# Spill tiles of a routed expert layer: the expert's weights copied inside SBUF by GpSimd, with a new interleaving of two lanes

### What does this kernel compute?

```python
def _combine_weights(logits):
    vals, idx = jax.lax.top_k(logits, K)              # K = 2, E = 8
    w = jax.nn.softmax(vals, axis=-1)
    onehot = (idx[..., None] == jnp.arange(E)).astype(w.dtype)
    return jnp.sum(w[..., None] * onehot, axis=-2)

def _token_moe(h, gw, gb, w1, b1, w2, b2):
    cw = _combine_weights(h @ gw + gb)
    out = jnp.zeros_like(h)
    for e in range(E):                                # w1[e]: 128 x 512, w2[e]: 512 x 128
        out = out + _ffn(h, w1[e], b1[e], w2[e], b2[e]) * cw[..., e:e + 1]
    return out
```

### Which lines change?

The resident weights of the first layer's experts become one buffer with each expert's w1, w2 and b1 side by side, loaded in one transfer. The fetch of a spill tile's weights leaves SyncE's program; GpSimd reads the index and copies 128 x 1028 float32 from the resident buffer instead, with the same three destinations and the same conditions on their reuse. In GpSimd's program the seven copies of a batch entry stand behind its scatters and ahead of its gathers, each a step of its own. The bit strings of ORDER are new for all five engines.

```diff
-        w1 = sb("w1", [128, E, DFF])
-        b1 = sb("b1", [128, E, NB])
-        w2 = sb("w2", [128, E, NB, 128])
+        spread = sb("spread", [128, E, CHOSEN])
+        w1 = spread[:, :, 0:DFF]
+        w2 = spread[:, :, DFF:2 * DFF].rearrange("p e (c n) -> p e c n", c=NB)
+        b1 = spread[:, :, 2 * DFF:CHOSEN]
...
         def route_sync(sp, L, p):
 
-            def fetch(j):
-                if j >= FETCHED:
-                    sp.wait_ge(*p.at("down", TURNS.index((1, j - FETCHED)) + 1))
-                e = sp.value_load(L.over[0:1, j:j + 1], min_val=0, max_val=E - 1)
-                sp.dma_start(L.fetched[j % FETCHED], A["spread"][:, bass.ds(e, 1), :].rearrange("p a n -> p (a n)"))\
-                    .then_inc(L.sem(f"fetched{j % FETCHED}"), 16)
...
-            yield
-            sp.wait_ge(*p.at("tturned", 3))
-            fetch(2)
-            for what, n in ((fetch, 3), (fetch, 4), (keep, 0), (fetch, 5), (fetch, 6), (keep, 1), (keep, 2), (keep, 3)):
-                yield
-                what(n)
+            for k in range(4):
+                yield
+                keep(k)
...
                 if o:
-                    pe.wait_ge(*p.at(f"fetched{e % FETCHED}", 16 * (e // FETCHED + 1)))
+                    pe.wait_ge(*p.at("fetched", e + 1))
...
+            def fetch(j):
+                if j == 0:
+                    pool.wait_ge(*p.at("over", 1))
+                elif j == 2:
+                    pool.wait_ge(*p.at("tturned", 3))
+                elif j >= FETCHED:
+                    pool.wait_ge(*p.at("down", TURNS.index((1, j - FETCHED)) + 1))
+                e = pool.value_load(L.over[0:1, j:j + 1], min_val=0, max_val=E - 1)
+                nc.gpsimd.tensor_copy(L.fetched[j % FETCHED], spread[:, bass.ds(e, 1), :].rearrange("p a n -> p (a n)"))\
+                    .then_inc(L.sem("fetched"), 1)
...
+            for j in range(OVER):
+                yield
+                fetch(j)
...
-        experts = [(b2[:], A["b2"]), (b1[:], A["b1"]), (w1[:], A["w1"]), (w2[:], A["w2"])]
+        experts = [(b2[:], A["b2"]), (spread[:], A["spread"])]
```

More of the change, by code:

```diff
@@ L170 @@
     "M0": {**_MOE, "placed": 16, "padded": 1, "best": 1, "ranks": 1, "slots": 1, "over": 1, "moved": 2 * 16 * 2 * T, "tiles0": 16, "tiles1": 16, "tturned": 4,
-           "xt": 4, **{f"fetched{n}": 16 * len(range(n, OVER, FETCHED)) for n in range(FETCHED)}, "up": TILES,
+           "xt": 4, "fetched": OVER, "up": TILES,
            "hid": TILES, "down": TILES, "shared": 1, "ycopied": 4, "kept0": 64, "kept1": 64, "acc": 3, "filled": 1},
@@ L177 @@
 SHARED = {"placed": "cleared", "tiles0": "q_first", "tiles1": "q_rest", "kept0": "k_parked",
-          "kept1": "mstacked", "fetched0": "picked0", "fetched1": "picked1",
-          "fetched2": "k_edged", "padded": "staged", "best": "negmax", "ranks": "key", "slots": "values", "over": "maxed",
+          "kept1": "mstacked", "fetched": "pv", "padded": "staged", "best": "negmax", "ranks": "key", "slots": "values", "over": "maxed",
           "tturned": "mturned", "xt": "mrows", "shared": "y", "ycopied": "osb"}
@@ L187 @@
     "SP":
-    "2f8b16bc1fff4027e980a5b7e643da5028c7ff211701ff045c1fe8255b7e643ea501464",
+    "2872e943e000bfd416bf5b42826bfae60019fc7f8001ff505afd6d0a09afd73a",
     "PE":
[L190 to L193, removed]
@@ L194 @@
-    "00000001000703ffffdbbbfffffe7a69fc77ff60fcf1ffef3fc73fc71010002208000180000000188062dfb7dfedc0002700"
-    "039fffffffffb8ffffff181800e3ed871de7ff8f038ff03fc2910400020400000022011b7ebc0000",
+    "d0c3c27c3300033ccc318f1e1e00e002c01f00038f7f7fffffffd8a44022220c30680700ff73ffe0640c8603110c01800002"
+    "00044ffff7bddffffff81f1ff1fffb890000004700000038c4c986642383214c81f0147befffddf7fffefdffffebfb8ffe48"
+    "1208047fffec7fff000000000047000000e7e7ff1c1278e38707e0e07e3c81c03f9dfbfbfffff7fdffff90010733ff021021"
@@ L196 @@
+    "0000600c000000000fdefffff7f7ffbfeffffffd20004144011110d83f67ffc0c8190c231e33800c0058000002cffff7bddf"
+    "fffff81f1ff1fffb890000002380000038c4c98a642383214c81f0147befffddf7fffefdffffebfb8ffe481208047fffec7f"
+    "ff000000000008e000000e3132629908c1c0c700f80b1efbfff77fdffeffffffffffffd20483ffff",
     "ACT":
-    "f30336bff001fe0f7dbefc7c400002ef3eb6dd437fe00fdffffafc00fc17fffe000000fe0effd00003fffff01fbfcf820100"
-    "000000383fbffffbfffffffff80000000082ffff8000000ffff40000ffffff01fe7f9f08040000000083dc0dffcfa6007fff"
@@ L199 @@
-    "fff0400202002fbb7d4720403ffc001ffffff07ff200000107fffefe40001ffffffe03ffeff1f100400000000e0feffffeff"
-    "fffffffe0000000087fffe00000003fffd00003ffe03d3db65a7f9f0400800003077000",
+    "f30331400ffe01f082030383effffd260a3210bc801fe08400000c1ff9f00003fffffffc00017fffe000003f8060183dfeff"
+    "ffffcff07c0100004000000007ffffffff7d00007ffffff0000bffff0007f0b26666560183fbfff7fffc039800f00091ffc0"
+    "0007fbf7dfffe808c146b2007f829c0080001ffe7c0000ffffffff00004ffffc00000fe018060f7fbffffff3fc1f00400010"
@@ L201 @@
+    "00000001ffffffffdf40001ffffffc00013ffff000000fe060183dfefffffffffe20ff8",
     "POOL":
-    "43f1a9cb1ffa1abfffc7fffedb4c000fffe003fffff000404c8200000007ffffff8ffe03ed9f0003fff800fff1ffe0040400"
-    "0000007ea236c1f0bd0bffff8ffe760007ffff001fffffff000404c8200000007ffffff8ffe03ed98001ffc007f19f879ffe"
-    "000800800004",
+    "438e3638e003e2c000380012498fffc0007ff000e001ffbfb377bdfbffd1fc00d48001e003f0499fff800ffe03e1999cc003"
+    "ffeffffff601bd31f800f8b0000e00049263fff0001ffc0038007fefecddef7efff47f003520007800fc1099fff80007ff00"
@@ L205 @@
+    "0e001ffbfbffffffffa",
     "DVE":
[L206 to L209, removed]
+    "f0301fc05793805123bc000003fffffff80a972e1288064924924badbd478a1448d000000f5d17dfea7fffffe00061008d23"
+    "3002fffffff9e5eeda9ffe000000002d11b003fffeefbffffd606f2483800489000001e7ebe5edfffffc0c298882d2481925"
@@ L210 @@
+    "eb6f51e2851236800000febe17dfea7fffffe00061008d233002fffffff9e5eeda9ffe000000002688cc00bffffffe797b9b"
+    "ff923f8",
 }
@@ L1673, in route_sync @@
             yield
-            sp.wait_ge(*p.at("over", 1))
-            fetch(0)
-            yield
-            fetch(1)
-            yield
             sp.wait_ge(*p.at("moved", 16 * 2 * T))
@@ L2227, in lay_out @@
         "wup": np.transpose(np.concatenate([i["L0_ffn_W_up"], i["L0_ffn_b_up"][:, None]], 1), (1, 0, 2)),
-        "w1": w1[0], "w2": w2[0], "b1": b1[0],
         "chosen": fetched(w1[1], w2[1], b1[1]), "spread": fetched(w1[0], w2[0], b1[0]),
```

### Where does the old version spend its time?

How to read it: one execution, slowest core, us unless ns; L and a number is a source line. 1 busy time by engine, 2 the same in 40 slices (tenths; PEclk the granted TensorE clock), 3 DMA queues, 4 the chain that set the end, 5 groups by cost and what they waited for, 6 DMA issues and landing times.

```text
span 1249.4 us, 19931 instructions
## 1 busy us (share of the span) xinstructions
PE 1020.6 (82%) x7052; PEld 599.4 (48%) x7128; DVE 757.8 (61%) x1964; ACT 608.5 (49%) x1196; POOL 440.1 (35%) x828
## 2 busy tenths in 40 slices
PE   6967757887879798879798877788879898968996
PEld 4964322334335387634365431234434467924464
DVE  4564589876567531467536579995587712368443
ACT  2023438653346475346442536854526474624751
POOL 3041133224343626263313331125434435354421
PEclk9587969889889898989889977998989898979998
DMA  8113000012421245622112200012142136613011
GB/s 285 54 33 90 22 0 1 20 43 70 107 74 36 65 124 159 188 67 53 36 34 79 72 11 1 1 44 79 52 119 46 42 87 191 188 45 103 2 35 51
DMA packets 71562, 87.79 MB, mean 70 GB/s; under 512 B 18822, under 2 KB 59894, under 8 KB 70903
## 3 DMA queue, kind: packets, MB, share of 16 engines
q1 hardware_dynamic: 68550, 81.83, 23.1%
q0 software_dynamic: 2048, 4.20, 1.0%
q10 hardware_dynamic: 864, 0.48, 0.1%
HBM read 58.80 MB, written 28.86 MB: 70 GB/s over the span
## 4 chain that ended last, share of the span: by engine, by line
PE 52%; DVE 23%; issue 7%; POOL 6%; ACT 5%; DMA 5%; SPq 1%; another core or an unknown queue 0%; ACTq 0%; POOLq 0%; DVEq 0%
PE banks L1507 5%; PE banks L1744 5%; PE banks L1758 4%; DVE sb_rmax L1636 4%; PE banks L1495 4%; DVE sb_arena L1427 3%; PE banks L1482 3%; PE banks L1960 2%; DVE sb_arena L1422 2%; PE banks L516 2%; PE banks L992 2%; PE banks L652 2%; PE banks L723 2%; PE banks L982 2%; PE banks L1950 2%
## 5 line engine op out<-in xcount | busy, mean ns | idle before, releaser
L1636 DVE TENSOR_REDUCE sb_rmax<-banks 128x1 f32<-128x384 f32 (+3 forms) x352 | 208.3, 636 | 113.0 <-PE banks L1484 111.2
L1565 ACT ACTIVATE sb_arena<-banks 128x512 f32<-128x512 f32 x320 | 179.3, 596 | 146.4 <-PE banks L1495 139.1
L1594 POOL TENSOR_SCALAR_AFFINE_SELECT sb_arena<-sb_arena 128x256 f32<-128x256 f32 x256 | 99.8, 409 | 154.2 <-ACT sb_arena L1565 154.1
L1358 ACT ACTIVATE sb_arena<-banks,sb_negmax 128x512 f32<-128x512 f32 x192 | 115.6, 698 | 46.3 <-PE banks L1303 37.0
L1482 PE MATMUL banks<-sb_arena,sb_qs 128*128 128x384 bf16 (+3 forms) x488 | 122.2, 315 | 14.4 <-DVE sb_rmax L1636 4.8
L1495 PE MATMUL banks<-sb_qs,sb_arena 128*128 128x384 bf16 (+3 forms) x492 | 112.5, 312 | 26.1 <-DVE sb_rmax L1636 11.9
L506 POOL TENSOR_SCALAR sb_var<-sb_mv 128x4 f32<-128x4 f32 x40 | 13.3, 333 | 264.0 <-DVE sb_mv L491 263.9
L1071 ACT ACTIVATE sb_arena<-banks 77x512 f32<-77x512 f32 x128 | 71.7, 587 | 52.9 <-PE banks L983 41.2
L1507 PE MATMUL banks<-sb_arena,sb_values 128*9 128x256 f32 (+7 forms) x1024 | 95.0, 468 | 1.3 <-POOL sb_arena L1594 0.7
L1484 PE MATMUL banks<-sb_trib,sb_identb 128*128 128x128 bf16 (+2 forms) x352 | 89.9, 255 | 4.3 <-issue 1.4
L1427 DVE TENSOR_SCALAR sb_arena<-sb_arena,sb_bw 128x2048 f32<-128x2048 f32 x64 | 87.2, 1373 | 2.1 <-ACT sb_arena L1358 0.4
(11 more groups left out here) (338 smaller groups left out, 2199.3 us busy)
## 6 DMA issues: line engine op xcount, KB each, us to landing
sb_arena<-in_spread SPq DMA_DIRECT2D x28, 514.0 KB, 4.0
sb_qs<-q_scratch SPq DMA_DIRECT2D x32, 288.0 KB, 4.6
q_scratch<-sb_region SPq DMA_DIRECT2D x16, 384.0 KB, 2.6
sb_arena<-k_scratch SPq DMA_DIRECT2D x16, 288.0 KB, 6.6
sb_arena<-in_chosen SPq DMA_DIRECT2D x8, 514.0 KB, 3.6
sb_w<-in_w SPq DMA_DIRECT2D x2, 2048.0 KB
q_scratch<-sb_region SPq DMA_DIRECT2D x16, 256.0 KB, 2.2
y_scratch<-sb_region SPq DMA_DIRECT2D x28, 128.0 KB, 3.9
```

Source lines behind the costliest of these rows:

```text
L1358: i = nc.scalar.activation(L.dist[h % 3][:, kb, :], (b2_, b3)[h % 2], ACT.Abs, bias=L.zk[:, kb, h:h + 1])
L1565: nc.scalar.activation(L.probs[:, u % SLOTS, :], bank_of(SELF_ORDER, ring, ("key", u)), ACT.Exp)\
L1594: i = nc.gpsimd.affine_select(out=o, in_=o, pattern=[[0, 2], [1, 128]], compare_op=ALU.is_ge, fill=0.0, base=0, channel_multiplier=-1)
L1636: nc.vector.tensor_reduce(L.rmax[:, t, g * GROUP + h0:g * GROUP + h0 + nh], bank_of(SELF_ORDER, ring, ("max", step))[:, 0:nh * kl] .rearra ...
```

### How fast was the old version?

| | before |
|---|---|
| median of 3 runs | 1251.19 us |
| profiled execution: time, span | 1251.1 us, 1249.4 us |
| TensorE products busy | 1020.6 us (82%) |
| VectorE busy | 757.8 us (61%) |
| ScalarE busy | 608.5 us (49%) |
| GpSimd busy | 440.1 us (35%) |
| granted TensorE clock, mean | 0.896 of full speed |
| DMA moved | 87.79 MB, 70 GB/s over the span |
| chain that ended last | PE 52%, DVE 23%, issue 7%, POOL 6%, ACT 5%, DMA 5% |

### What was predicted before the run?

The prediction took TensorE to set the pace where the change acts, with removed fetches returning nothing by themselves and copies hidden. Some 6 us from a freer DMA queue gave 1251 - 6 = 1245 us, range 1220 to 1272.

### Faster or slower?

New time over old: 1.0243, so slower.

The changed kernel took 1281.66 us, the median of 4 runs (1276.27 to 1284.61), beside 1249.8 us for the kernel before on the same chip: a ratio of 1.0243, with a 95% interval of 1.0183 to 1.0303. It is about 32 us slower, and the interval leaves open whether by more or less than 2%. The prediction was 1245 us with a range of 1220 to 1272, so it had the wrong direction and the time lies outside its range.

What follows compares the result with a forecast made beforehand.

Steps and rivals of the forecast that it cites:

- The order of both lanes is made anew on all five engines: Whole program, both lanes: effect of the new order unreadable from the rows, given no size, widening the range both ways.
- TensorE sets the pace in the routed layer: Experts' pass of the first routed layer: products of 0.89 us nearly without gap, TensorE busy 20.00 of 20.00 us.
- the copies hide from it there: Routed layer: 28 GpSimd copies, 1.2 us each, 34 us in all, hidden by about 7 us between buffer release and use.
- Less DMA traffic would return 6 us: Sorted tiles' reload and results' store, bare on the chain: each about 0.7 us sooner, some 6 us over four passes.
- A copy that waits holds up the other lane in GpSimd's program order: Strongest rival, GpSimd's program: 28 copies costing 0.8 us each add 22 us, about 1273 us; slower by over 1%: 0.28.

### Why was the prediction wrong?

**The main cause is the new interleaving of the two lanes, not the copies.** With the weights still fetched from DRAM and only the order of the five engines' programs new, the kernel took 1287.56 us (ratio 1.0271, 1.0202 to 1.0341), as slow as the changed kernel's 1281.66. With the copies and the old order, two of the copies placed so that they hold up nobody, it took 1252.70 us beside 1250.52 before.

**The step that failed: "The order of both lanes is made anew on all five engines, and its effect can't be read from these rows; it widens the range both ways."** The order was counted as a term of zero, and 27 us of range above the prediction were meant to cover it and everything else. It was the largest term of the change: 22 us with the copies where the changed kernel has them (1281.66 - 1259.66), 33 us with two of them moved (1286.07 - 1252.70), 37 us with fetches (1287.56 - 1250.85). The order touched all 1250 us of the run, while the copies touch some 90 us of each lane's round. Rows of one stage could not size it.

**TensorE sets the pace in the routed layer, and the copies hide from it there: right.** After the change TensorE was busy 39.37 of 40 us between 440 and 480 us, and no row shows it waiting for a copy. A copy took 1.05 us where 1.2 was estimated; all 28 took 29.2 us where 34 were. With the old order the copies were not free, for another reason (the held-up masks, below).

**Less DMA traffic would return 6 us: not seen with the old order, open with the new.** Traffic fell from 87.79 to 73.05 MB. With the old order the copies were not faster than the fetches at either placement tried (1259.66 us beside 1250.85, and 1252.70 beside 1250.52): in the trace at 1252.70 us the reload of the sorted tiles in round 1, bare on the chain, took 3.98 us where it had taken 4.24, and the store of the results 5.50 where it had taken 5.54. With the new order the four such transfers on the chain, first with fetches and then with copies, were these (start, length, what):

```profile
485.84 5.90 DMA sb_arena<-tile_scratch
527.26 6.16 DMA y_scratch<-sb_region
1079.23 4.61 DMA sb_arena<-tile_scratch
1122.35 5.57 DMA y_scratch<-sb_region
```

```profile
487.31 4.20 DMA sb_arena<-tile_scratch
528.16 3.97 DMA y_scratch<-sb_region
1074.77 4.07 DMA sb_arena<-tile_scratch
1115.37 3.70 DMA y_scratch<-sb_region
```

Together they are 6.3 us shorter with copies, about what was predicted, and the kernel took 1281.66 us where it took 1287.56 with fetches. But the intervals of the two ratios overlap (1.0183 to 1.0303 and 1.0202 to 1.0341), so a gain of the whole kernel is not shown.

**A copy that waits holds up the other lane in GpSimd's program order: a real mechanism, but not the one that decided.** With the old order and the copies put where the changed kernel has them, a copy waiting for TensorE's transposes stood ahead of the other lane's last two masks. TensorE idled 2.53 us, its granted clock was then 0.67 over 5.2 us (full speed before; 0.50, the lower of its two levels, from 448 to 451 us), and a later copy kept the other lane's norm until 459.98 us, where it had come at 452.21 before. That kernel took 1259.66 us; moving just two copies per routed layer gave 1252.70. So the mechanism was worth 7 us there, not the 22 at which the prediction priced it as its strongest rival. In the changed kernel the same move gave nothing (1286.07 us). That the rival's total of 1273 us lies nearer to the measured 1281.66 than the forecast does is luck.

**Where the new order loses it.** Up to the middle of the run with the old order and then with the new, and the other way round, the kernel took 1268.27 and 1267.41 us, beside 1259.66 with the old order throughout: each half alone costs 8 to 9 us, with whatever the join of the two orders costs in it. In a stretch between the leading lane's two routed layers (from 661 us to the second of them), in which no weights are copied or fetched for spill tiles, the new order needed 336.3 us (335.6 with fetches) for the 546 VectorE instructions that took 316.3 before. Part of it is that the products took longer: with the 1.4% of matmuls that the records before lack there made up for by the number of weight loads, TensorE's busy time over the stretch goes from 263.5 us (259.85 x 1722 / 1698) to 277.0 (277.30 x 1729 / 1731), at a mean granted clock of 0.89 where it was 0.91; the rest is idle time (52.8 to 59.3 us). With fetches in the new order the granted clock of the stretch was 0.91, as before, and the stretch was as long: TensorE was busy 270.4 us (266.95 x 1729 / 1707) and idle 65.2. So the loss does not hang on a lower clock.

One difference of the stages is plain in the traces: before, the two lanes' bump attentions (a sublayer that keeps VectorE busy) overlapped for 46 us in round 2 (784.3 to 830.2), and after for 25 us (796.1 to 821.5); then the lane behind finished its own until 875.4 us, and TensorE was busy 12.01 of the next 18.1 us at a granted clock of 0.69. Before, TensorE had a gap of that size too, at 0.88, from 891.5 to 911.7 us. The rows, before and then after (stretch and its length; busy time of TensorE, its weight loads, VectorE, ScalarE and GpSimd with the number of instructions; granted clock, DMA share, GB/s):

```profile
784.30:830.20 45.90, 35.81 (x228) 10.16 (x230) 43.68 (x70) 37.34 (x63) 4.70 (x4) 0.96 0.00 1
891.50:911.70 20.20, 14.16 (x85) 8.11 (x83) 10.77 (x34) 6.42 (x11) 8.46 (x10) 0.88 0.48 135
```

```profile
796.10:821.50 25.40, 20.54 (x111) 8.35 (x109) 21.15 (x45) 15.56 (x26) 4.51 (x4) 0.80 0.00 1
821.50:875.40 53.90, 48.05 (x313) 18.70 (x314) 41.41 (x69) 35.16 (x63) 17.61 (x27) 0.94 0.14 36
875.40:893.50 18.10, 12.01 (x58) 9.97 (x57) 9.42 (x28) 2.27 (x5) 5.25 (x8) 0.69 0.36 100
```

Whether this overlap is what makes the new order slower was not tried; that the order is, and in both halves, is shown. Which part of the new order costs most, and by what, stays open.

### What carries over to other kernels?

When a change comes with a new order of the whole program, take it as two changes and price the order first: run the old work in the new order and the new work in the old order. Here that separated an order that cost 22 to 37 us from copies that, in the old order, cost 9 us, or 2 once two of them were moved. Where a transfer becomes a copy in an engine's own program, its waits come with it, and everything behind it in that program waits too: put such a copy behind what another lane needs sooner.

### What was not expected of the hardware?

A short idle of TensorE cost more than its length. With the copies and the old order TensorE did almost nothing from 444.5 to 447.0 us, at full granted clock up to then; over the next 5.2 us, all busy, the granted clock was 0.67, and eight products took 1.92 us instead of 1.06. The products from the end of the wait up to the transposes at line 659 took 6.14 us (447.04 to 453.18); where the masks came in time, with two copies moved, the same ones took 4.50 (441.92 to 446.42), 1.64 us less.

GpSimd's copies also stretched VectorE's instructions. With the copies in the old order, two of them moved, VectorE was busy 768.4 us for 1964 instructions, where before it was 757.8 for the same 1964. By the two traces, the VectorE instructions that overlap a copy took 10.7 us longer in all than the median of their like before. How much it is depends on what VectorE does meanwhile: in the changed kernel, with as many copies, it was busy 760.0 us. GpSimd and then VectorE in that run, in order of time:

```profile
464.85 1.04 POOL L1804 COPY sb_arena<-sb_spread 128x1028 f32 x1 [2.74 <-PE banks L1743]
```

```profile
464.80 0.19 DVE L1890 TENSOR_TENSOR sb_region<-sb_region,banks 128x32 f32<-128x32 f32 x1
465.02 0.91 DVE L1891 TENSOR_TENSOR sb_region<-sb_region,sb_mask 128x32 f32<-128x32 f32 x1
465.97 0.19 DVE L1893 TENSOR_TENSOR sb_region<-sb_region 128x32 f32<-128x32 f32 x1
```

The instruction with two inputs from SBUF took 0.91 us and ended at 465.93 us, when the copy ended (465.89); its median is 0.206 us in this run. The one before it, with an input from PSUM, took 0.19 us, though it ended under the copy; it had begun 0.05 us ahead of it. The Trainium skill, "SBUF — State Buffer", section "Who interferes with whom", states that a VectorE instruction with two SBUF inputs contends with a GpSimd instruction that reads SBUF, and calls the ports that they share an exclusive lock; these rows agree. These 10.6 us hardly moved the end: the kernel took 1252.70 us beside 1250.52 (a ratio of 1.0020, 1.0001 to 1.0040).
